# The first query projection and its maxima beside the last chunk's minimum, values and context sums, in banks of their own

## The chip, the cores and the metric

The kernel runs on one core of a Trainium2 chip. The metric is the time of one execution on the device in microseconds (us); lower is better. The engines are TensorE (PE; its weight loads are PEld), VectorE (DVE), ScalarE (ACT), GpSimd (POOL) and SyncE (SP, which issues most DMAs). They run side by side, each with an instruction stream of its own, and meet at semaphores. PE writes its results into PSUM, eight banks of 512 fp32 values in each of 128 partitions.

## The reference

Two blocks, each with a residual and a layer norm, over x of 16 batches, 1024 rows and 256 columns. The first is attention with random features (16 heads of width 16, 64 features each), the second an attention over 64 chosen groups of 16 rows per batch.

```python
def softmax_kernel(data, proj, is_query):
    data_n = data * d ** (-0.25)
    dd = jnp.einsum('bhnd,md->bhnm', data_n, proj)
    diag = 0.5 * jnp.sum(data_n * data_n, axis=-1, keepdims=True)
    stab = jnp.max(dd, axis=-1, keepdims=True) if is_query else jnp.max(dd)
    return ratio * (jnp.exp(dd - diag - stab) + KERNEL_EPS)
...
qf = softmax_kernel(q, proj, is_query=True)
kf = softmax_kernel(k, proj, is_query=False)
k_sum = jnp.sum(kf, axis=-2)
d_inv = 1.0 / jnp.einsum('bhnm,bhm->bhn', qf, k_sum)
context = jnp.einsum('bhnm,bhnd->bhmd', kf, v)
out = jnp.einsum('bhnm,bhmd,bhn->bhnd', qf, context, d_inv)
...
x = _layernorm(x + attention(x))
x = _layernorm(x + ffn(x))
```

The maximum of the keys runs over everything (all batches, heads and rows), so no key feature is final before the last key is seen. The maximum of a query is that of its own row and head.

## The kernel before

The 16384 rows are worked in 32 chunks of 512 rows (NC = 32; two chunks are a batch), in two phases.

The first phase (step1 of each engine) makes, chunk by chunk, the key projection on PE, its split into a high and a low part by ACT and DVE, four feature units (feature_unit: 12 matmuls of 256 columns each into a pair of banks, with a maximum by DVE and an exponential by ACT behind each), and, one chunk late (the half of step1 called back), what depends on that chunk's maximum: cmin_row and scales spread the chunk's minimum over the partitions, DVE writes it into ncs and makes the arguments warg, ACT makes their exponential, PE the values (vproj), DVE their products vw, and PE the context sums (context_sums, 64 fp32 matmuls of two passes), which DVE copies to ctxs and sums to csum. In the loop all this runs beside the front half of the next chunk. After the last chunk there is no next one: step1(NC, front=False) runs the back half of chunk 31 by itself.

Between the phases come the products that need weights alone (the value bias, L1223, into bo2; the value sums, L1231, into svs), the minimum over all chunks (nstab) and the scales fscale, the sums per batch (bsum), and the projection of the first query chunk (query_first, L1213), which waits for all exponentials of the keys.

The second phase (step2; run_steps writes steps 0 to 6 out, runs six turns of a loop of four steps each and writes the last out) takes the query chunks. A step on PE has three query units, a num/den group of the chunk before, the fourth unit, the bias matmuls (L1267, L1270) once DVE has the four row maxima (rowmax, L846), the projection of the next query, and further on the feature pairs (L1285), which wait for the bias rows that SP sends out to memory and in again in another layout. In step 0 nothing of an earlier chunk is there yet. The units go to bank pairs by Q_PAIR: 0 and 1, 2 and 3, and again.

SP loads the splits of the query chunks (load_split, L296): that of chunk 0 when the values of chunk 30 are done, of chunk 1 when those of chunk 31 are, of chunk 2 when the projection of query 0 is.

Of the kernel before, what the change touches and what calls it, by code (L numbers as in the profile page):

```python
# [28 lines left out]
ALU = mybir.AluOpType  # L29
# [24 lines left out]
def performer_kernel(nc, x, xt, wq, wk, wv, wvs, wo, proj, cols, rows, fq, fk, fv, fo, consts, out):  # L54
    ctx = ExitStack()
    with ctx:
# [3 lines left out]
        def sem(name):  # L60
# [111 lines left out]
            kcp kcs kcd k1r k1d k2d css cst csd csr csa  # L172
# [73 lines left out]
        Q_PAIR = [0, 2, 0, 2]  # L246
        Y_BANK = [TB, NB]
# [225 lines left out]
        def _(act):  # L473
# [63 lines left out]
            step1(NC, 0, 0, front=False)  # L537
# [137 lines left out]
            query(0, 0, 1)  # L675
            squares(0)
# [3 lines left out]
            act.wait_ge(s["cxe"], NC)  # L680
# [32 lines left out]
        def _(dve):  # L713
# [75 lines left out]
            step1(NC, 0, front=False)  # L789
            dve.wait_ge(s["c_load4"], 16 * 6)  # L790
            dve.wait_ge(s["c_load3"], 16 * 10)
            dve.tensor_reduce(nstab[:], ncs[:], AX, ALU.min).then_inc(s["nst"], 1)
            dve.wait_ge(s["xsd"], NC)
            xs2 = xsum[:].rearrange("p (b k) g -> p g b k", k=CPB)
            dve.tensor_tensor(xsb[:], xs2[:, :, :, 0], xs2[:, :, :, 1], ALU.add).then_inc(s["xsbd"], 1)

            def query(n, par, o):
# [5 lines left out]
            query(0, 0, 1)  # L803
            dve.wait_ge(s["bo_ready"], 1)
            dve.tensor_tensor(bo2[:], bank[:, FB, 0:E], bo2[:], ALU.add).then_inc(s["bo_done"], 1)
            dve.wait_ge(s["svr"], 1)
            dve.tensor_scalar(svs[:].rearrange("p b g -> p g b"),
                              bank[:, MB, 0:4 * B].rearrange("p (g b) -> p g b", b=B),
                              colsb[:, 6:7], EPS, ALU.add, ALU.mult).then_inc(s["svd"], 1)
            dve.wait_ge(s["fsc"], 1)  # L810
            dve.wait_ge(s["cxe"], NC)
            dve.tensor_tensor(csum[:], csum[:], fscale[:].unsqueeze(2).to_broadcast([P, NC, 4]),
                              ALU.mult).then_inc(s["css"], 1)
            dve.wait_ge(s["css"], 1)
            cs2 = csum[:].rearrange("p (b k) q -> p b k q", k=CPB)
            dve.tensor_tensor(bsum[:], cs2[:, :, 0, :], cs2[:, :, 1, :], ALU.add).then_inc(s["cst"], 1)
            dve.wait_ge(s["cst"], 1)
            dve.wait_ge(s["svd"], 1)
            dve.scalar_tensor_tensor(bsum[:], svs[:], float(M), bsum[:], ALU.mult, ALU.add).then_inc(s["csd"], 1)
# [22 lines left out]
            def rowmax(c, t):  # L842

                dve.wait_ge(s["add"], T * c + t + 1)
                b = Q_PAIR[t]
# [101 lines left out]
            def step2(i, r):  # L947
# [11 lines left out]
                if k.a:  # L959
                    rowmax(c, 2)  # L960
                    rowmax(c, 3)
                if k.b:
                    bcheck(d, 1)
                    bnum(d, 1)
                if k.a:
                    bias(c)
                if k.q:
                    query(k.n, k.npar, 0)
                    query(k.n, k.npar, 1)
# [108 lines left out]
        def _(pe):  # L1078
# [131 lines left out]
            step1(NC, 0, front=False)  # L1210


            def query_first():  # L1213
                pe.wait_ge(s["stage_free"], 3)
                pe.wait_ge(s["ed"], T * NC)
                query(0, 0, 0, 0)
                query(0, 0, 0, 1)

            pe.wait_ge(s["c_load3"], 16 * 10)
            pe.wait_ge(s["c_load4"], 16 * 6)  # L1220
            pe.wait_ge(s["cxe"], NC)
            for g in range(EH):
                last = pe.matmul(bank[:, FB, 0:E], bvrep[:, g, :], wos[:, g, :], start=g == 0, stop=g == EH - 1)  # L1223
            last.then_inc(s["bo_ready"], 1)


            pe.wait_ge(s["xsbd"], 1)
            pe.wait_ge(s["cxe"], NC)
            for q in range(4):
                for g in range(EH):  # L1230
                    last = pe.matmul(bank[:, MB, q * B:(q + 1) * B], wvsum[:, g, q * P:(q + 1) * P], xsb[:, g, :],  # L1231
                                     start=g == 0, stop=g == EH - 1)
            last.then_inc(s["svr"], 1)
# [12 lines left out]
            def query_unit(c, par, t):  # L1246

                if t == 0:
                    pe.wait_ge(s["aqL"], 2 * c + 2)
                    pe.wait_ge(s["aqsq"], 2 * c + 2)  # L1250
                    need(pe, "be", 4 * c - 1)
                elif t == 1:
                    need(pe, "be", 4 * c)
                else:
                    pe.wait_ge(s["amx"], T * c + t - 1)
                unit1(Q_PAIR[t], t, kq[par][:, 0:EH, :], kq[par][:, EH:2 * EH, :]).then_inc(s["add"], 1)

# [127 lines left out]
            def k1(b, f3_b):  # L1385
                pe.wait_ge(s["kcd"], b + 1)
                pe.wait_ge(s["svd"], 1)
                if f3_b is not None:
                    pe.wait_ge(s["f5l"], f3_b + 1)
                elif b == 1:  # L1390
                    pe.wait_ge(s["p2d"], 2)
# [44 lines left out]
            def step2(i, r):  # L1436
# [57 lines left out]
            query_first()  # L1494
            pe.wait_ge(s["sc1"], 2)
            pe.wait_ge(s["bo_done"], 1)
# [154 lines left out]
```

## Time and profile before

| | |
|---|---|
| median of 3 runs | 1249.06 us (1242.39 to 1250.2) |
| profiled execution | 1247.49 us |
| its span in the profile | 1245.7 us |
| PE, DVE, ACT, POOL busy | 91%, 71%, 61%, 33% of the span |
| first phase ends about | 420 us |

The span is the time from the first to the last instruction in the profile; the execution's own time is a little longer. Times of the rows further down count from the span's start. A busy share is a mean over both phases. In the chain of waits each piece is work that had to end for the end to come when it came; "issue" is time in which the engine waited for nothing that the profile shows.

### The profile page before, as it was taken

What the parts mean: (1) busy time and instruction counts of PE and PEld (TensorE: products, weight loads), DVE (VectorE), ACT (ScalarE), POOL (GpSimd) and SP (SyncE); (2) the same over time, 40 slices, a digit from 0 to 9 for tenths busy, and PEclk for the clock granted to TensorE, in tenths of its full rate; (3) what the DMA queues carried; (4) which work ended last, traced back from release to release, by engine and by line L of the source; (5) the groups of instructions that cost most, each with busy time, mean ns of one, the idle gap of its engine ahead of it and who ended that gap; (6) DMA issues with size and microseconds to landing.
All of it is one profiled execution on the core that took longest, in us unless ns stands there. A gap on an engine that the chain in (4) does not pass through costs nothing.

```text
span 1245.7 us, 35226 instructions
## 1 busy us (share of the span) xinstructions
PE 1136.0 (91%) x14064; PEld 823.3 (66%) x14064; DVE 885.8 (71%) x1860; ACT 764.7 (61%) x1240; POOL 408.7 (33%) x437
## 2 busy tenths in 40 slices
PE   8999999999999778999899889989989989998885
PEld 7788888888888655565565556655656655655653
DVE  5677676777777455767877777776787787688675
ACT  5776767767777336665665665665566565566441
POOL 3112121212112022234444344345255255344322
PEclk9999999999999989999999999999999999999997
DMA  7433334243433223123132322322321421420112
GB/s 279 139 118 128 124 112 140 101 152 101 140 113 132 92 88 115 59 69 127 69 98 93 107 91 95 109 91 66 138 91 62 142 91 57 147 91 23 47 35 67
DMA packets 59149, 128.85 MB, mean 103 GB/s; under 512 B 4112, under 2 KB 45584, under 8 KB 50912
## 3 DMA queue, kind: packets, MB, share of 16 engines
q1 hardware_dynamic: 58176, 125.27, 30.0%
q0 software_dynamic: 784, 2.43, 0.6%
q8 instruction: 31, 0.51, 0.2%
q10 hardware_dynamic: 144, 0.52, 0.1%
q14 instruction: 14, 0.11, 0.0%
HBM read 73.68 MB, written 54.53 MB: 103 GB/s over the span
## 4 chain that ended last, share of the span: by engine, by line
PE 64%; DVE 21%; POOL 5%; issue 4%; DMA 3%; ACT 1%; SPq 0%; DVEq 0%; ACTq 0%; POOLq 0%
PE bank L1092 11%; PE bank L1317 8%; PE bank L1081 7%; DVE stab L846 6%; PE bank L1082 6%; PE bank L1083 6%; PE bank L1303 6%; PE bank L1168 5%; DVE bst L941 3%; PE bank L1285 3%; PE bank L1352 2%; DVE bst L922 2%; DVE vw L883 2%; DVE vw L877 2%; POOL ef L414 2%
## 5 line engine op out<-in xcount | busy, mean ns | idle before, releaser
L1092 PE MATMUL bank<-pbH,kq 64*128 64x256 f32 x2048 | 233.2, 300 | 39.2 <-DVE stab L846 33.0
L1092 PEld LDWEIGHTS bank<-pbH,kq 64*128 64x128 f32 x2048 | 173.1, 188 | 112.0 <-DVE stab L846 68.2
L598 ACT ACTIVATE e<-bank 128x1024 f32<-128x1024 f32 x128 | 124.1, 1021 | 130.4 <-PE bank L1289 130.4
L519 ACT ACTIVATE ef<-bank,negc 128x1024 f32<-128x1024 f32 x128 | 142.6, 1115 | 72.9 <-DVE negc L736 71.9
L846 DVE TENSOR_REDUCE stab<-bank 128x16 f32<-128x1024 f32 x128 | 153.2, 1215 | 26.1 <-PE bank L1092 26.0
L736 DVE TENSOR_REDUCE negc<-bank 128x1 f32<-128x1024 f32 x128 | 150.8, 1219 | 3.6 <-PE bank L1092 2.3
L1092 PE MATMUL bank<-pbN,kq 64*128 64x256 f32 x1024 | 145.6, 281 | 0.0
L1317 PE MATMUL bank<-wos,oT 128*128 128x256 f32 x496 | 120.6, 387 | 2.6 <-POOL oT L395 2.6
L395 POOL TENSOR_TENSOR oT<-vw 128x512 f32<-128x512 f32 x63 | 80.9, 1284 | 104.4 <-DVE vw L883 54.7
L799 DVE SCALAR_TENSOR_TENSOR kq<-bank,colsb,kq 128x512 fp32r<-128x512 f32 x64 | 48.1, 751 | 87.5 <-ACT kq L551 87.5
L364 POOL COPY xsum<-xsp 128x2 f32 (+1 forms) x31 | 5.7, 185 | 307.8 <-ACT xHL L491 307.8
L1317 PEld LDWEIGHTS bank<-wos,oT 128*128 128x128 f32 x496 | 92.0, 192 | 20.8 <-POOL oT L395 7.1
L1092 PEld LDWEIGHTS bank<-pbN,kq 64*128 64x128 f32 x1024 | 98.7, 189 | 0.0
L1303 PE MATMUL bank<-e,denS 128*32 128x512 f32 x504 | 70.5, 633 | 16.4 <-DVE vw L883 16.4
L381 POOL TENSOR_TENSOR rstd<-rstd,mhalf 128x4 f32<-128x4 f32 x32 | 32.4, 1014 | 159.9 <-DVE rstd L907 159.9
L627 ACT ACTIVATE ef<-ef,nmr,rstd 128x256 f32<-128x256 f32 x124 | 67.2, 589 | 20.7 <-POOL ef L414 20.6
L1081 PE MATMUL bank<-wvH,xHL 128*128 128x256 f32 x256 | 78.1, 305 | 0.0
L551 ACT ACTIVATE kq<-bank,colsb 128x512 fp32r<-128x512 f32 x64 | 44.0, 688 | 54.2 <-PE bank L1083 54.2
L375 POOL TENSOR_TENSOR xr<-xs,bo 128x1024 f32<-128x1024 f32 x32 | 76.3, 2384 | 0.0
L760 DVE TENSOR_TENSOR vw<-bank,vw 128x256 f32<-128x256 f32 x128 | 45.4, 418 | 42.5 <-ACT vw L504 42.5
L365 POOL TENSOR_TENSOR xHL<-xs,xHL 128x1024 fp32r<-128x1024 f32 x31 | 73.7, 2378 | 0.0
L1083 PE MATMUL bank<-wvH,xHL 128*128 128x256 f32 x256 | 72.3, 282 | 0.0
(196 smaller groups left out, 2662.3 us busy)
## 6 DMA issues: line engine op xcount, KB each, us to landing
xsplit<-xHL SPq DMA_DIRECT2D x32, 1024.0 KB, 4.8
xHL<-xsplit SPq DMA_DIRECT2D x32, 1024.0 KB, 4.9
xs<-in_x SPq DMA_DIRECT2D x32, 512.0 KB, 6.0
xs<-in_xt SPq DMA_DIRECT2D x31, 512.0 KB, 5.6
out<-ef SPq DMA_DIRECT2D x15, 1024.0 KB, 9.2
bias_rows<-bhl SPq DMA_DIRECT2D x32, 128.0 KB, 1.7
bst<-bias_rows SPq DMA_DIRECT2D x128, 16.0 KB
out<-ef SPq DMA_DIRECT2D x2, 512.0 KB, 3.0
```

Of the source, the lines that this page charges most:

```text
L375: pl.tensor_tensor(xr[par][:], xs[par][:], bo2[:].unsqueeze(1).to_broadcast([P, T, E]), ALU.add).then_inc(s["axr"], 1)
L395: pl.tensor_tensor(oT[:, g, :], nrec[g], rden[g], ALU.mult).then_inc(s["bot"], 1)
L519: act.activation(ef[par][:, t, :].rearrange("p (g e f) -> p e g f", g=EH, e=2), bank[:, b:b + 2, :].rearrange("p e (g f) -> p e g f", g=EH ...
L598: act.activation(e2[g][:, 2 * jj:2 * jj + 2, :], bank[:, 2 * jj:2 * jj + 2, :], ACT.Exp).then_inc(s["be"], 1)
L736: dve.tensor_reduce(negc[par][:, t:t + 1], bank[:, b:b + 2, :].rearrange("p e f -> p (e f)"), AX, ALU.max, negate=True).then_inc(s["negd"], 1)
L846: dve.tensor_reduce(stab[:, t].rearrange("p (g w e h) -> p w e g h", w=2, e=2, h=4)[:, 0], bank[:, b:b + 2, :].rearrange("p e (g h m) -> p ...
L1081: pe.matmul(dst, wH, vH, start=start, stop=False)
L1082: pe.matmul(dst, wH, vL, start=False, stop=False)
L1083: return pe.matmul(dst, wL, vH, start=False, stop=stop)
L1092: last = pe.matmul(bank[:, b + e, cols_], k_[h_, g, rows_], p_[h_, :], start=n == 0, stop=n == 2)
L1303: last = pe.matmul(bank[32 * j:32 * j + 32, bk, :], m[:, g, 32 * j:32 * j + 32], e2[g][:, j, :], start=True, stop=True)
L1317: last = pe.matmul(bank[:, Y_BANK[n], (t % 2) * E:(t % 2 + 1) * E], oT[:, g, t * P:(t + 1) * P], wos[:, g, :], start=g == 0, stop=g == EH - 1)
```

## The change

Four things are done.

- PE projects query 0 right behind the last feature unit of chunk 31, as soon as the exponentials of its first two units are there (banks 0 and 1), and only then takes up chunk 31's minimum, values and scales. The value bias and the value sums follow (in free columns of banks 6 and 7), then step 0.
- The first query's units go to banks 0, 1 and 4, 5 (FIRST_Q_PAIR), as 2 and 3 hold chunk 31's values.
- The context sums of chunk 31 move on PE into step 0, between the fourth unit and the bias matmuls. DVE takes them up (last_context) behind the row maxima, and makes the sums per batch behind the bias.
- DVE and ACT follow in order: DVE makes the minimum over the chunks ahead of the values' products, the query's low parts between the two; ACT writes the query's high parts ahead of the last exponential of the arguments.

The sums and the products themselves stay as they are. The diff, cut to what matters:

```diff
         Q_PAIR = [0, 2, 0, 2]
+        FIRST_Q_PAIR = [0, 4, 0, 4]
+
+        def q_bank(c, t):
+            return (FIRST_Q_PAIR if isinstance(c, int) and c == 0 else Q_PAIR)[t]
...
 # ScalarE
-            step1(NC, 0, 0, front=False)
...
             query(0, 0, 0)
             query(0, 0, 1)
+            step1(NC, 0, 0, front=False)
+            act.wait_ge(s["dTr"], NC)
             squares(0)
...
-            act.wait_ge(s["cxe"], NC)
             kcopy(0)
...
 # VectorE
-            step1(NC, 0, front=False)
+            dve.wait_ge(s["crr"], NC)
+            dve.tensor_reduce(crow[:], bank[96:97, SB, P:2 * P], AX, ALU.min).then_inc(s["crd"], 1)
...
-            dve.tensor_reduce(nstab[:], ncs[:], AX, ALU.min).then_inc(s["nst"], 1)
             dve.wait_ge(s["xsd"], NC)
             xs2 = xsum[:].rearrange("p (b k) g -> p g b k", k=CPB)
             dve.tensor_tensor(xsb[:], xs2[:, :, :, 0], xs2[:, :, :, 1], ALU.add).then_inc(s["xsbd"], 1)
+            dve.wait_ge(s["cbd"], NC)
+            dve.tensor_copy(ncs[:, NC - 1:NC], bank[:, XB, CB:CB + 1]).then_inc(s["ncl"], 1)
+            dve.scalar_tensor_tensor(
+                warg[:].rearrange("p (t h) -> p t h", h=H),
...
+            dve.wait_ge(s["ncl"], 1)
+            dve.tensor_reduce(nstab[:], ncs[:], AX, ALU.min).then_inc(s["nst"], 1)
...
             query(0, 0, 0)
             query(0, 0, 1)
+            for t in range(T):
+                if t == 0:
+                    dve.wait_ge(s["wd"], NC)
+                dve.wait_ge(s["vr"], 2 * (NC - 1) + t // 2 + 1)
+                dve.tensor_tensor(
+                    vw[:, t, :, 0:D],
...
             dve.wait_ge(s["bo_ready"], 1)
-            dve.tensor_tensor(bo2[:], bank[:, FB, 0:E], bo2[:], ALU.add).then_inc(s["bo_done"], 1)
+            dve.tensor_tensor(bo2[:], bank[:, SB, E:2 * E], bo2[:], ALU.add).then_inc(s["bo_done"], 1)
...
+            def last_context():
+                dve.wait_ge(s["cxr"], NC)
+                dve.tensor_copy(ctxs[:, NC - 1, :], bank[:, XB, 0:E])
+                dve.tensor_reduce(csum[:, NC - 1, :], bank[:, XB, 0:E].rearrange("p (q m) -> p q m", m=M), AX,
+                                  ALU.add).then_inc(s["cxe"], 1)
+
+            def batch_sums():
+                dve.wait_ge(s["fsc"], 1)
+                dve.wait_ge(s["cxe"], NC)
...
                 if k.a:
                     rowmax(c, 2)
                     rowmax(c, 3)
+                if isinstance(c, int) and c == 0:
+                    last_context()
...
                 if k.a:
                     bias(c)
+                if isinstance(c, int) and c == 0:
+                    batch_sums()
...
 # TensorE
-            step1(NC, 0, front=False)
...
-            pe.wait_ge(s["cxe"], NC)
+            def value_bias():
...
+                pe.wait_ge(s["crd"], NC)
...
+            def value_sums():
...
+                pe.wait_ge(s["wargd"], NC)
...
                 elif t == 1:
                     need(pe, "be", 4 * c)
+                    if isinstance(c, int) and c == 0:
+                        pe.wait_ge(s["ed"], T * NC)
...
-                unit1(Q_PAIR[t], t, kq[par][:, 0:EH, :], kq[par][:, EH:2 * EH, :]).then_inc(s["add"], 1)
+                unit1(q_bank(c, t), t, kq[par][:, 0:EH, :], kq[par][:, EH:2 * EH, :]).then_inc(s["add"], 1)
...
             def k1(b, f3_b):
...
+                if isinstance(b, int) and b == 0:
+                    pe.wait_ge(s["cxe"], NC)
...
                 if k.f3 is not None:
                     f3(k.f3)
+                if isinstance(c, int) and c == 0:
+                    pe.wait_ge(s["svd"], 1)
+                    context_sums(NC, 0)
+                    pe.wait_ge(s["bo_done"], 1)
                 if k.a:
                     bias(c, k)
...
-            query_first()
+            pe.wait_ge(s["stage_free"], 3)
+            pe.wait_ge(s["ed"], T * (NC - 1) + 2)
+            query(0, 0, 0, 0)
+            query(0, 0, 0, 1)
+            cmin_row(NC)
+            vproj(NC, 0, 0)
+            scales(NC)
+            for t in range(1, T):
+                vproj(NC, 0, t)
+            value_bias()
+            value_sums()
             pe.wait_ge(s["sc1"], 2)
-            pe.wait_ge(s["bo_done"], 1)
             run_steps(pe, step2)
```

## Rows read from the trace of the kernel before

**Rows 1.** The page's first part: busy us (share of the span) and instructions.

```profile
PE 1136.0 (91%) x14064; PEld 823.3 (66%) x14064; DVE 885.8 (71%) x1860; ACT 764.7 (61%) x1240; POOL 408.7 (33%) x437
```

**Rows 2.** Windows by stage: length, busy of PE, PEld, DVE, ACT, POOL, clock, DMA.

```profile
300.00:400.00 100.00, 100.00 (x1810) 86.13 (x1810) 72.12 (x135) 71.26 (x103) 18.86 (x16) 1.00 0.37 126
400.00:430.00 30.00, 24.09 (x483) 21.02 (x471) 15.71 (x34) 12.23 (x13) 1.28 (x1) 0.94 0.36 124
430.00:450.00 20.00, 13.56 (x115) 11.07 (x118) 10.21 (x18) 6.68 (x12) 3.67 (x3) 0.91 0.23 76
```

**Rows 3.** Chain of waits through the seam: start, duration (us), engine, tile, line.

```profile
409.36 1.75 PE bank L1092 x24
...
413.32 2.55 issue
...
416.32 2.88 PE bank L1092 x14
...
420.69 0.38 PE bank L1115 x2
...
421.39 0.12 PE bank L1082
...
421.98 0.31 PE bank L1121 x2
...
423.04 1.07 ACT vw L504
...
424.13 1.43 DVE vw L760 x4
...
425.60 2.09 PE bank L1168 x125
...
428.62 1.10 PE bank L1223 x4
429.72 1.69 PE bank L1231 x16
...
432.42 0.23 PE bank L1082
...
434.99 0.76 DVE kq L799
...
435.77 0.70 ACT sq L557
...
436.61 2.90 PE bank L1092 x24
...
443.21 0.64 PE bank L1267 x16
...
444.77 1.70 DMA bias_rows<-bhl
```

**Rows 4.** Windows at the seam, columns as in rows 2: the clock stands third last.

```profile
417.00:418.90 1.90, 1.90 (x22) 1.88 (x18) 1.12 (x2) 0.00 (x0) 0.00 (x0) 0.50 0.03 9
...
438.00:439.50 1.50, 1.50 (x15) 1.21 (x12) 1.22 (x1) 0.00 (x0) 1.35 (x3) 0.50 0.32 126
```

**Rows 5.** Timeline at the seam, ACT and DVE: start, duration, line, operation, count.

```profile
420.48 1.11 ACT L519 ACTIVATE ef<-bank,negc 128x1024 f32<-128x1024 f32 x1 [0.17 <-DVE negc L736]
...
438.26 4.89 DVE L846 TENSOR_REDUCE stab<-bank 128x16 f32<-128x1024 f32 x4 [0.74 <-PE bank L1092]
```

**Rows 6.** Chain of waits in the second phase: num/den groups of 16 matmuls.

```profile
668.79 3.59 PE bank L1303 x16
...
765.22 1.93 PE bank L1303 x16
...
1051.09 3.58 PE bank L1303 x16
```

**Rows 7.** The page's DMA queues (code packets) and issues (us to landing).

```profile
q8 instruction: 31, 0.51, 0.2%
...
xHL<-xsplit SPq DMA_DIRECT2D x32, 1024.0 KB, 4.9
```

More of the change, by code:

```diff
@@ L171, in performer_kernel @@
             aqp aqH aqsq aqL add amx abr abH abL bwr axr
-            kcp kcs kcd k1r k1d k2d css cst csd csr csa
+            kcp kcs kcd k1r k1d k2d ncl css cst csd csr csa
             bdd be bnr bln brc brt bru bna bot byr bz bst bve bve0 brs brs0 bx1 plr pld p2r p2d
@@ L795, in _ @@
             dve.tensor_tensor(xsb[:], xs2[:, :, :, 0], xs2[:, :, :, 1], ALU.add).then_inc(s["xsbd"], 1)
+            dve.wait_ge(s["cbd"], NC)
+            dve.tensor_copy(ncs[:, NC - 1:NC], bank[:, XB, CB:CB + 1]).then_inc(s["ncl"], 1)
+            dve.scalar_tensor_tensor(
+                warg[:].rearrange("p (t h) -> p t h", h=H),
+                bank[:, XB, 256:384].rearrange("p (t h) -> p t h", h=32)[:, :, 0:H],
+                bank[:, XB, CB:CB + 1],
+                negc[1][:].unsqueeze(2).to_broadcast([P, T, H]),
+                ALU.subtract, ALU.add).then_inc(s["wargd"], 1)
+            dve.wait_ge(s["ncl"], 1)
+            dve.tensor_reduce(nstab[:], ncs[:], AX, ALU.min).then_inc(s["nst"], 1)
             def query(n, par, o):
@@ L803, in _ @@
             query(0, 0, 1)
+            for t in range(T):
[4 more added lines that the diff above has]
+                    vw[:, t, :, 0:D],
+                    bank[:, VB + t // 2, (t % 2) * E:(t % 2 + 1) * E].rearrange("p (h d) -> p h d", d=D),
+                    vw[:, t, :, D:2 * D], ALU.mult).then_inc(s["vd"], 1)
             dve.wait_ge(s["bo_ready"], 1)
-            dve.tensor_tensor(bo2[:], bank[:, FB, 0:E], bo2[:], ALU.add).then_inc(s["bo_done"], 1)
+            dve.tensor_tensor(bo2[:], bank[:, SB, E:2 * E], bo2[:], ALU.add).then_inc(s["bo_done"], 1)
@@ L806, in _ @@
             dve.wait_ge(s["svr"], 1)
             dve.tensor_scalar(svs[:].rearrange("p b g -> p g b"),
-                              bank[:, MB, 0:4 * B].rearrange("p (g b) -> p g b", b=B),
+                              bank[:, XB, CB + 16:CB + 16 + 4 * B].rearrange("p (g b) -> p g b", b=B),
                               colsb[:, 6:7], EPS, ALU.add, ALU.mult).then_inc(s["svd"], 1)
[L810 to L819, printed above, removed]
+            def last_context():
[3 more added lines that the diff above has]
+                                  ALU.add).then_inc(s["cxe"], 1)
@@ new lines, in batch_sums @@
+            def batch_sums():
+                dve.wait_ge(s["fsc"], 1)
+                dve.wait_ge(s["cxe"], NC)
+                dve.tensor_tensor(csum[:], csum[:], fscale[:].unsqueeze(2).to_broadcast([P, NC, 4]),
+                                  ALU.mult).then_inc(s["css"], 1)
+                dve.wait_ge(s["css"], 1)
+                cs2 = csum[:].rearrange("p (b k) q -> p b k q", k=CPB)
+                dve.tensor_tensor(bsum[:], cs2[:, :, 0, :], cs2[:, :, 1, :], ALU.add).then_inc(s["cst"], 1)
+                dve.wait_ge(s["cst"], 1)
+                dve.wait_ge(s["svd"], 1)
+                dve.scalar_tensor_tensor(bsum[:], svs[:], float(M), bsum[:], ALU.mult, ALU.add).then_inc(s["csd"], 1)
@@ L844, in rowmax @@
                 dve.wait_ge(s["add"], T * c + t + 1)
-                b = Q_PAIR[t]
+                b = q_bank(c, t)
                 dve.tensor_reduce(stab[:, t].rearrange("p (g w e h) -> p w e g h", w=2, e=2, h=4)[:, 0],
@@ L1209, in _ @@
             step1(NC - 1, 1)
-            step1(NC, 0, front=False)
[L1213 to L1220, printed above, removed]
-            pe.wait_ge(s["cxe"], NC)
[L1222 to L1229, printed above, removed]
-                for g in range(EH):
-                    last = pe.matmul(bank[:, MB, q * B:(q + 1) * B], wvsum[:, g, q * P:(q + 1) * P], xsb[:, g, :],
-                                     start=g == 0, stop=g == EH - 1)
-            last.then_inc(s["svr"], 1)
+            def value_bias():
+                pe.wait_ge(s["c_load3"], 16 * 10)
+                pe.wait_ge(s["c_load4"], 16 * 6)
+                pe.wait_ge(s["crd"], NC)
+                for g in range(EH):
+                    last = pe.matmul(bank[:, SB, E:2 * E], bvrep[:, g, :], wos[:, g, :], start=g == 0, stop=g == EH - 1)
+                last.then_inc(s["bo_ready"], 1)
+            def value_sums():
+                pe.wait_ge(s["xsbd"], 1)
+                pe.wait_ge(s["wargd"], NC)
+                for q in range(4):
+                    for g in range(EH):
+                        last = pe.matmul(bank[:, XB, CB + 16 + q * B:CB + 16 + (q + 1) * B],
+                                         wvsum[:, g, q * P:(q + 1) * P], xsb[:, g, :], start=g == 0, stop=g == EH - 1)
+                last.then_inc(s["svr"], 1)
             def query(n, par, i, o):
```

## The prediction

> **What bounds the kernel now.** I read the page first. PE is busy for 91% of the span and DVE for 71% [rows 1], but that is a mean over two phases with different limits, so the second view is the windows by stage. In 300 to 400 us, in the loop of the first phase, PE is busy for 100.00 of 100 us: there the matmuls themselves are the limit. In 400 to 430 it is busy for 24.09 of 30 us and in 430 to 450 for 13.56 of 20 [rows 2]: 12.4 us of idle PE at the seam between the phases, and the seam is where the edit lies. The third view is the chain of waits through the seam [rows 3]; read it from top to bottom. After the last feature unit of chunk 31 (the row of 2.88 us at 416.32, so up to 419.20) no engine has a queue of ready work: the chain hops from DVE's minimum to cmin_row on PE (420.69), to the scales (421.98), ACT's exponential (423.04), DVE's four products (424.13), PE's context sums (425.60 for 2.09), DVE's copy and sum, the value bias and value sums (428.62 and 429.72), and only then the query projection, ACT, DVE and ACT again (up to 436.47), the first query unit (436.61), the four row maxima and the bias matmuls at 443.21. From 419.20 to 443.21 are 24.0 us for two pieces of work that do not need each other. That is the stretch in which the change must pay. The fourth view is PE's granted clock: 0.50 in 417.0 to 418.9, behind the stop of 2.55 us at 413.32, and 0.50 again in 438.0 to 439.5, behind the idle time before 436.61 [rows 3, 4]. These are the 1.2 GHz level.
>
> **The change part by part.** The order of the PE stream sets the sum, so I walk along it with prices of before.
>
> *Query projection first.* Its waits: the split input of chunk 0 (that load is issued after chunk 30's values, before the seam, and a load of its kind lands in 4.9 us [rows 7]), and the exponentials of units 0 and 1 of chunk 31, which come before those of units 2 and 3; the last of all starts at 420.48 [rows 5]. So PE starts at 419.20. It is 12 matmuls of 512 columns at 0.23 us [rows 3], 2.76 us, and I add 0.2 because the clock is still at the half level for the first few tenths [rows 4]: up to 422.15.
>
> *cmin_row, values and scales behind it.* Before, cmin_row ran at 420.69, as soon as the minimum was there. Now it stands behind the projection and starts at 422.15: 1.45 us later. This is what the overlap costs the last chunk. Then 0.38 for it, 24 matmuls of 256 columns at 0.12 (2.88), 0.31 for the broadcast and about 0.28 for the transpose [rows 3]: 3.85 us, up to 426.0.
>
> *Value bias and value sums,* 1.10 and 1.69 us [rows 3], move ahead of the units: up to 428.8. Their conditions are early: the minimum's row (about 422.9) and the new arguments (about 424.4).
>
> *Do DVE and ACT keep up?* ACT ends the last exponential of chunk 31 at 421.6 (420.48 plus 1.11, [rows 5]), writes the two high parts of the query (0.70 each by the squares of the same size [rows 3]) up to 423.0 and stands at the wait for the arguments until 424.4; behind that wait are its squares and the batch scales. The exponential takes 1.07 [rows 3], so 425.5. DVE after the arguments: the minimum over chunks (about 0.2), then two low parts at 0.76 [rows 3], up to 426.1; ACT's squares then end at 426.9. The first unit needs them at 428.8. So 1.9 us of cover; if it were gone, DVE would set the start, and the gain shrinks by what the lows are late. DVE's four products (1.43, [rows 3]) follow up to 427.6, then the addition for bo2 and the scaling of the value sums, about 0.4 and 0.3; the latter waits for 428.8 and ends at 429.2, ahead of the first row maximum. These cost nothing.
>
> *Units and maxima.* Two units take 1.75 us at the full clock [rows 3], one 0.9. Before, two took 2.90 at the half level [rows 3, 4]; in the new order PE has worked without a stop since 419.20, so I take the full clock. First unit 428.8 to 429.7; then DVE's four maxima are the limit, 4.89 us together [rows 5]: up to 434.6. Banks 4 and 5 for units 1 and 3 keep clear of the values in 2 and 3.
>
> *The last context sums* now stand behind unit 3 on PE. Unit 3 waits for the second maximum (429.7 + 2.45 = 432.15) and ends at 433.05, and 2.09 us of context sums [rows 3] end at 435.15. The bias matmuls behind them wait for the fourth maximum, 434.6, so the sums lie under the maxima but for 0.5 us. Their evacuation on DVE (a copy and a sum over 256 columns; a product over as many took 1.43 / 4 = 0.36, [rows 3], so some 0.8 for both) falls into the time in which PE makes the bias and ACT copies it, 443.21 to 444.4 before; the batch sums, about 0.8 us, lie after the bias, where DVE then only waits for ACT's next query.
>
> *Sum.* The bias matmuls start at 435.15 in place of 443.21: 8.05 us earlier. What follows (bias rows out and in again by DMA, from 444.77 on [rows 3]) keeps its order and shifts as a whole. Bounds: 8.6 if the context sums disappear wholly under the maxima; 5 or less if one stop of the kind at 413.32 is added, below.
>
> **Code loading.** PE stopped for 2.55 us at 413.32 with 16 of the 128 context matmuls still to come and no wait in the program there; the view calls it issue time [rows 3]. The program comes in 31 packets, 0.51 MB [rows 7], some 16 KB each, and this is the first straight code behind a loop. The change leaves what lies ahead of that point alone, so I keep this stop. The Trainium skill, Runtime: NRT & Kernel Launch, Instruction fetch mechanics, says that an engine's sequencer fetches the next block while the present one runs, and that a taken branch out of what it holds makes it wait. By that rule the new order, which has no new branch, adds no stop, and the sum stays 8.05; by the row as a price for one more block that comes late it would be about 4.4. The stop is a rival below.
>
> **The rivals.**
> A, another block of code late. PE now runs without the pauses in which blocks could come early, and two loads of 1 MB (chunk 1, chunk 2) start together when the values are done, about 426, because the projection is already through. Price: 2.55, and two units at the half level behind it, 2.90 against 1.75, so 3.7 in all [rows 3]: gain 4.4, 1243.1. Against it: elsewhere in the seam the chain has no such stop.
> B, the DMA. The two loads land one after the other, 4.9 each [rows 7]: 435.8 if nothing overlaps. The bias rows now go out at about 436.7 (8.05 before 444.77). If the loads run 2 us longer they push that round trip (1.70 for its first half, [rows 3]) back by 2: gain 6 or less, 1241.5 to 1244. The next projection, at 436, needs only the first load, at 431.
> C, slower: the clock in the later steps. In the loop of the second phase a group of 16 num/den matmuls takes 1.93 us at 765.22 but 3.59 at 668.79, and 3.58 at 1051.09 [rows 6]: three such groups, one in every second turn of the loop of four steps, each 1.66 us dearer. A shift of 8 us places the steps otherwise against whatever the chip goes by. If the chip starts its watch with the kernel, six turns could hold none (5.0 us won) or six (5.0 lost). Five more groups than before eat the gain; it needs 13, two and more per turn, to be slower by 1%: 1247.49 - 8.05 + 13 x 1.66 = 1261. Against it: a late group lengthens its turn by 1.66 us and so moves the next steps by itself, and the trace shows one in two turns, never two running. The Trainium skill, TensorE: Matmul & The Clock Gate, What's actually happening, says that the activity watch runs freely and is not restarted by a kernel; by that rule an 8 us shift decides nothing and the groups spread alike in both kernels, as my forecast has it.
> D, more than I count: the code is packed otherwise, and the stop at 413.32 with its half clock (3.7) vanishes: gain 11.8, 1235.7.
>
> **How the numbers follow.** The profiled execution took 1247.49 us with a span of 1245.7; the median of the runs is 1249.06, 1.6 above. The sum gives 1239.4 from the one and 1241.0 from the other, and I say 1240.2. Chances: forecast 0.70, A 0.11, B 0.08, C 0.05, D 0.06. Range: from 1247.49 - 8.6 - 5.0 = 1234 to 1247.49 - 4.4 + 5.0 = 1248; it holds A, B and D and leaves out C and the ends, under 2 in 10. One per cent is 12.5 us, about what a measurement of this kernel tells from no change. Faster by more than that needs D or fewer dear groups on top of the sum: 0.11. Slower by more than 1% is the far part of C: 0.03. Within 1%: 0.86.
>
> **What would show it.** In the profile after: the query projection right behind the last feature unit, about 419; cmin_row about 1.5 us later than 420.69; the first query unit at about 429 at the full clock and four maxima without a gap; the last context sums between unit 3 and the bias matmuls; the bias at about 435; the granted clock at its half level no longer before the bias. The forecast is wrong if PE shows issue time of 2 us between 429 and 436 (A), if the bias rows' round trip is longer than before (B), or if the bias is 8 us early and the end is not (C).

## The result and the profile after

| | before | after |
|---|---|---|
| median | 1248.97 us (20 runs, 1240.62 to 1257.67) | 1239.80 us (20 runs, 1233.84 to 1245.01) |
| profiled execution, its span | 1247.49, 1245.7 | 1238.81, 1237.0 |

The ratio is 0.9927 with an interval of 0.9907 to 0.9947: 9.2 us between the medians, 8.7 between the profiled executions. Faster by 0.7%, so within 1%.

The lines have moved: a feature or query unit is L1128 (L1092 before), the context sums L1204, the key or query projection and the values L1117 to L1119, the value bias L1252, the value sums L1260, the row maxima L878, the bias L1298 and L1301, the pairs L1316, a num/den group L1334. First the page of after, busy time and the queue that loads code, against [rows 1, 7].

```profile
PE 1134.2 (92%) x14064; PEld 820.5 (66%) x14064; DVE 885.5 (72%) x1860; ACT 765.3 (62%) x1240; POOL 409.4 (33%) x437
...
q8 instruction: 31, 0.51, 0.2%
```

The same work with as many instructions, in fewer microseconds. Next the windows of after, with the columns of [rows 2] (the clock stands third last); the last is the stretch at the half level.

```profile
400.00:430.00 30.00, 26.97 (x438) 23.41 (x427) 18.43 (x39) 16.17 (x21) 4.18 (x4) 1.00 0.37 131
430.00:450.00 20.00, 16.69 (x256) 11.16 (x258) 7.89 (x18) 7.31 (x10) 1.29 (x1) 0.83 0.37 133
...
442.40:449.20 6.80, 6.25 (x37) 2.63 (x36) 0.39 (x2) 3.42 (x4) 0.00 (x0) 0.51 0.30 106
```

The two stretches of the seam have 6.3 us of idle PE in place of 12.4. The chain of waits of after (start, duration, what), beside [rows 3], and further down the dear num/den groups, beside [rows 6]:

```profile
409.87 1.75 PE bank L1128 x24
...
413.82 2.55 issue
...
416.83 1.63 PE bank L1128 x24
418.46 0.43 PE bank L1117
...
421.40 0.31 PE bank L1151 x2
...
425.34 0.86 PE bank L1252 x4
426.20 1.69 PE bank L1260 x16
427.89 0.93 PE bank L1128 x12
...
432.23 1.99 PE bank L1204 x118
...
434.39 0.33 PE bank L1298 x10
...
435.71 1.69 DMA bias_rows<-bhl
...
440.70 0.97 PE bank L1316 x9
...
446.01 3.39 PE bank L1334 x16
...
565.13 3.60 PE bank L1334 x16
...
756.28 3.60 PE bank L1334 x16
...
947.47 3.58 PE bank L1334 x16
...
1138.62 3.58 PE bank L1334 x16
```

Read the starts. From the unit row of 24 matmuls in front of the seam to the bias matmuls it was 33.85 us (409.36 to 443.21, [rows 3]) and is now 24.52 (409.87 to 434.39): 9.33 less. 8.08 of it lie behind the last feature unit (443.21 - 419.20 = 24.01 before, 434.39 - 418.46 = 15.93 after). The other 1.25 lie ahead of it: the stop of 2.55 us is still there, but in this execution the units behind it ran at the full level, 1.63 where they took 2.88. The shift is kept to the end: from the bias to the end of the span it is 802.5 us before and 802.6 after. As the unit row in front of the seam starts 0.51 us later in after, the spans differ by 8.08 + 1.25 - 0.51 - 0.12 = 8.70 us.

The timeline of after, DVE and ACT, shows the cover that the prediction counted on (start, duration, line, operation, count).

```profile
424.64 1.25 ACT L561 ACTIVATE sq<-bank,colsb 128x512 f32<-128x512 f32 x2
...
428.84 4.66 DVE L878 TENSOR_REDUCE stab<-bank 128x16 f32<-128x1024 f32 x4 [0.58 <-PE bank L1128]
434.43 0.42 DVE L837 COPY ctxs<-bank 128x256 f32<-128x256 f32 x1 [0.93 <-PE bank L1204]
```

ACT's squares are done at 425.9, 2.0 us before the first unit needs them. The four maxima run without a gap to 433.50; then DVE waits 0.93 us for the context sums.

### The profile page after: what moved, and what is told of

The parts are those of the page before. It is cut to its first block, busy times and chain, and to the rows that moved or that the text cites. A ratio compares the mean times of both kernels' runs of the same rounds, so it can differ in the third digit from the quotient of the medians.

```text
span 1237.0 us, 35226 instructions
## 1 busy us (share of the span) xinstructions
PE 1134.2 (92%) x14064; PEld 820.5 (66%) x14064; DVE 885.5 (72%) x1860; ACT 765.3 (62%) x1240; POOL 409.4 (33%) x437
## 4 chain that ended last, share of the span: by engine, by line
PE 65%; DVE 21%; issue 5%; POOL 4%; DMA 3%; ACT 1%; SPq 0%; DVEq 0%; ACTq 0%; POOLq 0%
PE bank L1128 11%; PE bank L1348 8%; PE bank L1117 7%; PE bank L1118 6%; PE bank L1119 6%; PE bank L1334 6%; DVE stab L878 6%; PE bank L1204 5%; DVE bst L973 3%; PE bank L1316 3%; PE bank L1383 2%; DVE bst L954 2%; DVE vw L915 2%; DVE vw L909 2%; PE bank L1465 2%
## 5 line engine op out<-in xcount | busy, mean ns | idle before, releaser
L1128 PE MATMUL bank<-pbH,kq 64*128 64x256 f32 x2048 | 230.6, 298 | 37.0 <-DVE stab L878 33.7
L1128 PEld LDWEIGHTS bank<-pbH,kq 64*128 64x128 f32 x2048 | 170.8, 186 | 110.7 <-DVE stab L878 69.5
L878 DVE TENSOR_REDUCE stab<-bank 128x16 f32<-128x1024 f32 x128 | 153.1, 1215 | 28.5 <-PE bank L1128 28.5
L1128 PE MATMUL bank<-pbN,kq 64*128 64x256 f32 x1024 | 144.3, 278 | 0.0
L1128 PEld LDWEIGHTS bank<-pbN,kq 64*128 64x128 f32 x1024 | 97.2, 186 | 0.0
L1334 PE MATMUL bank<-e,denS 128*32 128x512 f32 x504 | 71.5, 641 | 16.3 <-DVE vw L915 16.3
L1117 PE MATMUL bank<-wvH,xHL 128*128 128x256 f32 x256 | 78.1, 305 | 0.0
L1118 PE MATMUL bank<-wvL,xHL 128*128 128x256 f32 x256 | 72.2, 282 | 0.0
L1119 PE MATMUL bank<-wvH,xHL 128*128 128x256 f32 x256 | 72.2, 282 | 0.0
```

Of the source, the lines that this page charges most:

```text
L1117: pe.matmul(dst, wH, vH, start=start, stop=False)
L1118: pe.matmul(dst, wH, vL, start=False, stop=False)
L1119: return pe.matmul(dst, wL, vH, start=False, stop=stop)
L1128: last = pe.matmul(bank[:, b + e, cols_], k_[h_, g, rows_], p_[h_, :], start=n == 0, stop=n == 2)
L1334: last = pe.matmul(bank[32 * j:32 * j + 32, bk, :], m[:, g, 32 * j:32 * j + 32], e2[g][:, j, :], start=True, stop=True)
```

## The experiments

The theory: the gain is the order of PE's stream alone. The projection with its tail on ACT and DVE lies under chunk 31's back half (part one), the context sums lie under the maxima (part two); the separate banks pay nothing by themselves, and a third gain, on the clock, comes from PE not standing still. Rivals: the banks are what matters; one of the parts is worth nothing; the gain is the clock's alone. "Seam" is below the distance that was 33.85 and 24.52 above.

### Part two undone: context sums ahead of the first unit

```diff
             value_bias()
             value_sums()
+            pe.wait_ge(s["svd"], 1)
+            context_sums(NC, 0)
...
-                    pe.wait_ge(s["svd"], 1)
-                    context_sums(NC, 0)
```

> The changed kernel, but the context sums of chunk 31 stand ahead of the first query unit again, and DVE evacuates them ahead of the row maxima. Theory 1 (PE's own work is the bound through the seam; the sums lie under the maxima only in the new place): the first unit comes about 2.0 us later than in the changed kernel (10.1 in place of 8.1 us behind the end of the query projection's matmuls at 421.40 plus 6.5), bias matmuls 2.0 us later, total about 1242, a gain of about 7 of the 9. Rival 1 (the gain is the query projection alone, the place of the context sums is worth nothing): the bias comes no later than in the changed kernel, total 1240.

1245.34 us (10 runs), ratio to before 0.9987 (0.9959 to 1.0015). The chain:

```profile
428.38 2.06 PE bank L1204 x125
430.44 1.63 PE bank L1128 x23
432.07 2.36 issue
...
434.75 1.24 DVE stab L880
...
439.10 1.08 PE bank L1298 x16
```

The first unit starts 2.55 us later than in after (430.44 for 427.89), of which 2.06 are the sums. The expectation had 2.0 for the bias and 1242 in all. But then PE stops for 2.36 us inside the second unit with no wait of the program there, and runs at the half level from about 436 on. The seam is 29.15, 4.6 longer than in after. The size was missed because the price of an order is not the sums alone: a stop such as rival A feared did come here, and in after it did not. That the stop goes with the place of the code and not with this order is shown further down, by the same order with a shorter loop.

### Part one undone: the projection behind the value sums

```diff
-            query(0, 0, 0, 0)
-            query(0, 0, 0, 1)
             cmin_row(NC)
...
             value_bias()
             value_sums()
+            query(0, 0, 0, 0)
+            query(0, 0, 0, 1)
```

and the same move on ACT and DVE.

> The changed kernel, but the query projection stands behind the values and the value sums again, on PE, ACT and DVE; the context sums stay between the fourth unit and the bias. Theory 1: ACT and DVE's work on the query (0.7, 0.75 and 0.7 us behind the last projection) is uncovered again, and PE idles 1.5 us for the minimum; bias matmuls 4 to 5 us later than in the changed kernel, with the first units at the half clock, total about 1244. Rival 2 (the place of the projection does not matter since PE has the same work in the seam either way): bias within 1.5 us of the changed kernel, total 1240 to 1241.

1245.06 us (10 runs), ratio 0.9991 (0.9956 to 1.0025). The chain:

```profile
418.38 1.72 issue
420.10 0.59 PE bank L1151 x2
...
425.97 0.86 PE bank L1252 x4
...
431.40 0.70 ACT kq L555
...
433.74 1.00 PE bank L1128 x12
...
440.61 0.49 PE bank L1298 x16
```

PE has nothing while DVE makes the minimum (1.72 us), and the projection's tail on ACT and DVE stands on the path again before the first unit at 433.74. The seam is 31.06, 6.5 longer than in after. But not all of it is the order: PE was at the half level (0.50 in the windows) from about 417.8 to 424.4. It fell behind the stop of 2.53 us at 413.51 and before the 1.72 us of idle time, so this idle time is not what lowered it. It shows in the two matmuls of L1151 (0.59 for 0.31), and from cmin_row to the value bias it is 5.87 us (425.97 - 420.10) where after has 3.94; with 0.26 on the units ahead (1.88 for 1.62) that is 2.2 us. The other 4.3 at most are the order, within the 4 to 5 that were expected; part one is the larger one. In both of these runs the gain in the median is lost; their intervals still hold the 4.7 and 2.8 us by which the seams are shorter than before's.

### The banks alone

```diff
-        FIRST_Q_PAIR = [0, 4, 0, 4]
+        FIRST_Q_PAIR = [0, 2, 0, 2]
...
                         pe.wait_ge(s["ed"], T * NC)
+                        pe.wait_ge(s["vd"], T * NC)
```

> The changed kernel, but the first query's units use banks 0 to 3 as every later query does, and unit 1 waits for the four value products that free banks 2 and 3. Theory 1: the products end at about 426.3 and unit 1 starts at about 428.8, so the wait costs nothing: bias and total as in the changed kernel to 0.3 us, 1240. Rival 3 (the banks of their own are what makes the overlap possible): unit 1 waits, the bias comes 1 us or more later, 1241 or more.

1239.85 us (10 runs), ratio 0.9954 (0.9927 to 0.9981), the time of after. Its chain has the first unit at 427.92 and the bias rows at 435.91, where after has 427.89 and 435.71. DVE is through with the values 2.5 us before the second unit starts (its last four products in after run from 424.90 to 426.31, the second unit from 428.82), so "banks of their own" is in the change but carries nothing of the gain.

### The clock alone: spare matmuls in the kernel before

Nine matmuls of 512 columns, whose result nothing reads, stand ahead of the first unit of before.

```diff
             query_first()
+            for _ in range(9):
+                pe.matmul(bank[:, DN, :], wsplit["wq"][0][:, 0, 0:P], wsplit["wq"][0][:].rearrange("p a e -> p (a e)"),
+                          start=True, stop=True)
```

> The kernel before with nine spare matmuls of 512 columns into an idle bank between the query projection and the first unit, to keep PE busy there. It measures the part of the gain that is the clock of the first units. Theory 1: the granted clock is 1.00 in the first two units, they take 1.75 in place of 2.90 us, but the maxima stay the limit, so the bias comes 0.7 to 0.9 us earlier than in the kernel before; total about 1248. Rival 4 (the clock is most of the gain): bias 3 us or more earlier, total 1246 or less. If the clock stays at 0.50, the idle time ahead of the units is not what lowers it.

1249.14 us (10 runs), ratio 1.0016 (0.9984 to 1.0047): not to be told apart from before. Its chain:

```profile
441.20 0.99 PE bank L1092 x12
...
442.21 4.67 DVE stab L846 x4
...
446.92 0.64 PE bank L1267 x16
```

From the first unit to the bias it is 5.72 us in place of 6.60 [rows 3], so the clock at the units is worth 0.9 of the gain at most. In this execution the half level behind the stop lasted from 417.3 to 427.5, far longer than in the profile of before, and the seam was 37.3. That made the time as a whole inconclusive.

### After, once more

> The changed kernel once more, beside the kernel before on the same chip, with the granted clock of every run. Theory 1 (the seam is 8 us shorter whatever the clock does): at equal mean clock the changed kernel is 7 to 8 us faster. Rival 4 (a good part of the measured 9 us is that the changed kernel meets the half clock less often): at equal mean clock it is only 4 to 5 us faster, and its runs scatter less than those of before.

1239.94 us (9 runs) against 1245.07 for before (18 runs): ratio 0.9939 (0.9917 to 0.9961). The profiled execution has a seam of 24.31 and again the full level at the projection. After repeats itself to 0.1 us in the median; it is before whose median has moved, by 3.9 us. The mean granted clock of every execution says where. Medians at some of its values, over all runs whose clock is on record (82 of before, 29 of after; us, number of runs):

```text
clock    before        after
0.977    1251.9 (11)   -
0.981    1247.2 (8)    1240.6 (4)
0.982    1244.5 (13)   1240.3 (13)
0.984    1243.0 (5)    1237.9 (3)
0.986    1240.2 (5)    -
```

Before runs anywhere from 0.973 to 0.987, and a thousandth of mean clock goes with some 1.3 us ((1251.9 - 1240.2) / 9). At like clock after is 4.2 to 6.6 us faster, and its nine runs here lie within 4.3 us where the 18 of before spread over 13. That is below the 7 to 8 of the first theory and nearer to the rival's 4 to 5: by this table part of the 9 us is that after spends less time at the half level. Why it is less than the seam's 8.08 is argued and not shown: part of the half level of before lay inside its seam (some 6.8 us, about 416.2 to 419.6 and 436.7 to 440.1) and is gone, so two kernels with a like mean clock do not have like clocks outside the seam. The stretch behind the stop varies: 3.4 us in the profile of before, 10.2 in the one with spare matmuls, whose code is the same up to there. That the scatter of before's runs comes from it is not shown.

### Further in the same direction: context sums behind the next projection

```diff
-                if isinstance(c, int) and c == 0:
-                    pe.wait_ge(s["svd"], 1)
-                    context_sums(NC, 0)
...
                 if k.q:
                     query(k.n, k.npar, k.ni, 1)
+                if isinstance(c, int) and c == 0:
+                    pe.wait_ge(s["svd"], 1)
+                    context_sums(NC, 0)
```

> The changed kernel, but the last context sums (and DVE's sums behind them) stand behind the bias matmuls and the next query's projection, in the time in which PE waits for the bias rows to come back (2.5 us idle before 440.70). Theory 1 (PE's work is the bound up to the bias): the bias starts about 1.8 us earlier, at the fourth maximum (about 432.6 counted as in the changed kernel), and of it 1.4 to 1.8 us stay at the first feature pairs; total 1238 to 1238.5. Rival 1 (the DMA trip and what is queued behind the projection take it back): the first feature pairs come no earlier, total 1240. If a block of code comes late behind the 256 instructions of the sums, it is slower than the changed kernel.

1236.43 us (10 runs), ratio 0.9921 (0.9891 to 0.9951). The chain (lines one lower than in after):

```profile
429.33 0.93 PE bank L1127 x12
...
430.28 4.66 DVE stab L878 x4
...
435.08 0.64 PE bank L1297 x16
...
438.89 2.02 PE bank L1203 x125
...
441.83 0.41 PE bank L1425 x2
442.24 0.90 PE bank L1315 x9
```

From the first unit to the bias 5.75 us in place of 6.50: the 0.9 us by which the sums stick out of the maxima are gone but for a step of 0.14, and not the 1.8 that were expected. The pairs come no earlier for it, as the rival had it: from the first unit to the pairs it is 12.91 us (12.81 in after), as the transposes of batch 0's contexts (L1425) now wait for the context sums right in front of them. So they were moved behind the first pairs too:

```diff
-                if k.ctx is not None:
+                if k.ctx is not None and not (isinstance(c, int) and c == 0):
                     k1(k.ctx, k.f3)
...
                     pairs(c, par, ci, 0, k.q)
+                if isinstance(c, int) and c == 0:
+                    k1(k.ctx, k.f3)
```

> The kernel with the last context sums behind the next query's projection, and with the transposes of batch 0's contexts (which have to wait for these sums' evacuation) behind the first feature pairs in place of ahead of them. Theory 1: the first pairs no longer wait for the sums but only for the bias rows: about 1 us earlier than with the transposes ahead, 28.5 us in place of 29.4 behind the diagonal matmuls of chunk 31 at the full clock; total 1235 to 1236. Rival: DVE's blocks of the contexts and the matmuls behind them come late, and the num/den group starts no earlier: 1236.5.

1238.64 us (10 runs), ratio 0.991 (0.9878 to 0.9941). The chain:

```profile
441.26 0.39 PE bank L1425 x2
...
442.71 1.89 PE bank L1434 x8
...
446.60 3.25 PE bank L1333 x16
```

The num/den group starts where it did (446.60, after 446.01, with bias at 433.50 and 434.39): what was won ahead of the pairs is given back to the matmuls over the sums per batch (L1434) behind them, as the rival had it; 1235 to 1236 was expected. The variant before this one was run again:

> The kernel with the last context sums behind the next query's projection once more, for its interval. As measured before: 1236 to 1237, with the granted clock a little higher than in the changed kernel; the rival that the first 10 runs were luck would have it at 1239 to 1240.

1239.07 us (12 runs), ratio 0.9928 (0.99 to 0.9955). Its first median of 1236.43 was mostly scatter. Against after's 0.9927 and 0.9939 neither variant is shown to be better.

### The stop of 2.55 us: where does it sit?

If the stop belongs to the first straight code behind PE's loop of the first phase, one turn written out behind a loop one turn shorter should move it out of the seam, and the same work is done.

```diff
-            with pe.Fori(1, NC // 2 - 1) as i:
+            with pe.Fori(1, NC // 2 - 2) as i:
                 step1(2 * i + 1, 1)
                 step1(2 * i + 2, 0)
+            step1(NC - 3, 1)
+            step1(NC - 2, 0)
             step1(NC - 1, 1)
```

> The changed kernel with PE's loop of the first phase one turn shorter and that turn written out: same work, but the straight code begins two chunks, about 25 us, earlier and its blocks of code end elsewhere. Code theory: the stop of 2.5 us at 413.8 goes to the corresponding place near 388, and none is left in the seam. Rival (the stop comes from the load of 1 MB that starts at 409.9): the stop stays near 414. Total within 1 us of the changed kernel either way.

1264.3 us (4 runs), ratio 1.0127 (1.0086 to 1.0169): 24 us slower than after, with no more work. The page's row of code packets, and the chain in the loop of the second phase:

```profile
q8 instruction: 80, 1.31, 0.4%
```

```profile
680.49 3.60 issue
...
782.46 2.87 issue
...
1083.65 2.89 issue
```

The 2.55 us did leave the seam, which is 22.27 here (412.08 to 434.35): the chain has 1.19 us of issue at 388.14, where the stop was expected, and 0.84 and 0.82 at 402.90 and 417.88, the last of them still in the seam. The rival, a stop that comes from a load and stays near 414, falls. But 80 packets of code are fetched in place of 31, and PE stops about every 101 us, once per turn of the second phase's loop, where after has no stop beyond 1.1 us. The long stops stand at the head of a turn, right behind the branch back. With part two undone on top of it:

> The kernel with the context sums ahead of the first unit, in which PE stopped for 2.36 us behind the second unit, now also with PE's loop one turn shorter, so that the blocks of code end elsewhere. Code theory: the stop moves away from the units or to another place; without it the bias comes 2.0 to 2.2 us later than in the changed kernel in place of 4.7, and the total is about 1242 in place of 1245. Rival (the stop belongs to the order of the work, a wait that the profile does not show): it stays between the second and the third unit.

1264.38 us (5 runs), ratio 1.0128 (1.0088 to 1.0167). The stop inside the second unit is gone too, and the seam is 24.23, 1.96 longer than with the loop alone shortened: the true price of context sums ahead of the units is the 2.0 us of the sums; the rest of the 4.6 above was the stop and its clock. The total was missed for the same refetching.

Is it the written-out turn that costs, or where the code behind it comes to lie? Twenty matmuls of 16 columns at the start of PE's program, 80 PE instructions whose result nothing reads, move all that follows, in the kernel with the shorter loop:

```diff
             for _ in range(14):
                 pe.matmul(bank[:, XB, 0:P], zero, zero, start=True, stop=True)
+            for _ in range(20):
+                pe.matmul(bank[0:32, XB, 0:16], zero[:, 0:32], zero[:, 0:16], start=True, stop=True)
```

> The kernel with PE's first loop one turn shorter (1264 us, 72 packets of code), with 20 tiny fp32 matmuls (80 instructions of PE, under 1 us, into an idle bank) added among the zero matmuls at the start, where PE waits for its first input anyway. The written-out turn is 942 instructions, 3.68 blocks of 256; with 80 more it is 3.99 blocks, so the loop of the second phase stands against the blocks as in the changed kernel. Code theory: the packets fall back to about 35 and the 24 us are gone: 1239 to 1240. Rival (the written-out turn itself, or its place, costs the 24 us): 1264 stays.

1244.42 us (10 runs), ratio 0.996 (0.993 to 0.999). The 72 packets of the expectation were 80, as shown above. The page of this kernel, and the waits (in all, times, longest):

```profile
q8 instruction: 35, 0.57, 0.2%
```

```profile
PE bank L1204 <- issue: 6.1, 3, 3.2
```

Twenty of the 24 us are back and the refetching is gone; the rest of what was expected is not, as three stops now fall into context sums (3.17 us at 28.98, 2.59 at 416.56, 0.38 at 438.17). And the same twenty matmuls at the start of after:

> The changed kernel with nothing but the same 20 tiny matmuls at the start. Counted from the records the loop of the second phase is 1712 instructions (6.69 blocks) and lies on 7 blocks; 80 instructions further on it lies on 8. Code theory: the blocks are fetched anew in every turn, 70 packets or so, total about 1264, 24 us slower than the changed kernel, though no work but 1 us ahead of the first input is added. Rival: 1240 to 1241.

1252.4 us (10 runs), ratio 1.0047 (1.0011 to 1.0082), 12.6 us slower than after. Page and chain:

```profile
q8 instruction: 59, 0.97, 0.3%
```

```profile
679.13 4.90 issue
...
781.80 4.26 issue
...
881.38 4.67 issue
```

The place of the code it is, then. The direction came as expected, the size half: in this execution the loop stopped in three of its turns and then no more, which was not explained. Its seam, without the stop, is 21.51 (411.89 to 433.40); a stop of 2.50 us stands at 29.63 instead.

The records of PE say where the stops sit. Count them from the program's start, each loop once, and take the number of the first record behind a stop: 2498 in before and in after, 3010 for the 2.36 us with the context sums ahead, 2498, 3010 and 3522 with the shorter loop, 705, 3520 and 4032 with the padding added to it, 705 in padded after. To within 3 records these are whole multiples of 256 apart, the block of the expectations above. So the stops in straight code fall on ends of blocks, wherever the edit puts these.

## Why the prediction was right, and where not

1240.2 was said, 1239.8 came. That the two agree to 0.4 us is luck: the median of before alone moved by 3.9 us when it was taken again, and 1.25 us of the shorter seam are no part of the sum. The steps are what counts.

*The sum.* From the end of the last feature unit to the bias the prediction had 15.95 us (419.20 to 435.15); the profile has 15.93. The terms differ more than the sum: that it holds to 0.02 is luck too, as errors of up to 0.4 cancel. Projection 2.95 predicted, 2.94 measured, but for another reason: the 0.2 for the half level was not needed, as the clock was at the full level, and the first matmul took 0.43 in place of 0.23. cmin_row, values and scales 3.85, measured 3.94. Value bias and sums 2.79, measured 2.55: the value bias took 0.86 in place of 1.10. In these runs it takes 1.10 where it stands behind a wait (before, and with spare matmuls) and 0.86 behind PE's own work. The maxima 4.89, measured 4.66.

*The term that was mis-sized* is the context sums "under the maxima but for 0.5 us": between the end of the maxima and the bias lie 0.89 us. The sums themselves took from 432.23 to 434.39, 2.16, and were priced nearly right at 2.09; unit 3 took 0.98 for 0.9. What was early were the maxima: 433.50 is 5.61 behind the first unit's start, where the prediction had 5.8, and the bias 6.50 where it had 6.35. The variant with the sums moved on, 0.75 us shorter from unit to bias, confirms it.

*The covers.* The 1.9 us ahead of the first unit was 2.0. cmin_row, which the overlap was to delay by 1.45 us, came 2.94 us behind the last unit (421.40 - 418.46) where it had come 1.49 behind it (420.69 - 419.20): 1.45. What that buys was shown by undoing part one.

*The clock.* The prediction took the full level for the two first units, which came, and the half level behind the stop, which did not. That is 1.25 us of the seam that the sum did not have. It was the luck of the execution: with the same code up to there the two units took 1.62 in the second profile of after, and 2.70 and 2.38 in two of the three with the context sums moved on. What the change did take away is the half level at the first query units. The next stretch of it stayed: 442.3 to 449.1 in after, 7.9 to 14.7 us behind the bias, and 450.3 to 457.2 in before, 7.1 to 13.9 behind it.

*Rival A* (another block of code late) did not happen in after, but its mechanism was shown to be real one edit away: with the context sums ahead, 2.36 us. The argument against it, that the chain had no such stop elsewhere, was too weak; it was decided by how the code lay. No branch was added there either, so no new branch does not mean no new stop. The Trainium skill, Runtime: NRT & Kernel Launch, Instruction fetch mechanics, calls the crossing of a block boundary mostly hidden. Mostly holds in after, with 31 packets and one stop above 1.1 us; the 2.36 and 2.55 us in straight code are the exceptions.

*Rival B* (the loads push the bias rows' round trip back): from bias rows to pairs 5.03 us before (444.77 to 449.80 in the chain of waits) and 4.99 after. It fell.

*Rival C* (more dear num/den groups): four in the loop after, where the prediction read three groups at 1.66 us each before [rows 6]; from 461.90 to 1170.17 before and from 453.07 to 1162.97 after, the same groups in the chain of waits, it is 708.3 and 709.9 us, so the one more cost its 1.6. The tail behind them took 1.5 less (75.5 and 74.0), which was not explained; the end kept the whole shift because the two cancel. The place of the dear groups does move with the kernel, 565, 756, 947 and 1139 in place of 669, 860 and 1051, but their number hardly. From one execution to the next they stayed: 564, 755, 946 and 1137 in the second profile of after. So their place goes with the kernel. The Trainium skill, TensorE: Matmul & The Clock Gate, What's actually happening, has a watch that the kernel does not restart; no run here shows that, and places that come again do not point to it.

*Rival D* (the stop goes, and its half clock): of its 3.7 us the half clock's share came, 1.25, without the stop going; for that it takes a move of the code. Where it left the seam, that was 2.3 to 3.0 us shorter (22.27 and 21.51 for 24.52), and the refetching in the loop took a multiple of that.

## What to carry to other kernels

Where a chain hops over all engines with short work, price the new order as a walk along the engine whose stream is moved, and look for who is ready behind it; the price of such a walk held here, with single terms off by up to 0.4 us that happened to cancel. A new resource that comes with a new order (the banks) need not carry any of the gain: try it by itself. And before a few microseconds are credited to an order, compare the code packets and the issue time of both kernels: a block that falls late, or a loop that comes to lie otherwise, is worth more than the edit.

## What the runs showed of the hardware that was not expected

- Code placement. One turn of PE's first loop written out cost 24 us, 80 instructions at the start of after cost 12.6, and the same 80 in the former gave back 20. The number of code packets (31, 80, 59, 35) goes with it, and so do stops of 2.5 to 4.9 us once per turn of a later loop. The records of PE give 942 instructions for the written-out turn and 1712 for a turn of the second loop. The Trainium skill, Runtime: NRT & Kernel Launch, Instruction fetch mechanics, gives 2048 instructions held for PE, filled in blocks of 256. By those figures, an estimate, 942 and 80 are 2 short of four blocks, so that the padded kernel's second loop lies as after's does, and 1712 are 6.7 blocks, which lie on seven or eight according to the start. With the block ends put where the stops in straight code stand, the same records have the second loop on seven blocks in after (records 5590 to 7300) and with padding and shorter loop (6610 to 8320), and on eight with the shorter loop alone (6532 to 8242) and with padding alone (5669 to 7379): the two on eight are the two that refetch. That eight do not fit beside a block fetched ahead is argued from that, not shown. The Trainium skill says in the same section that only two such lines are held, with 32 KiB beside it, its size for most engines. For PE this trace shows more: a loop of 6.7 blocks ran all its turns with 31 packets for the whole program.
- Straight code can be late as well: 2.53 to 2.82 us behind the first loop in every kernel that kept its place, and 2.36 us in the second unit behind the context sums.
- The time of before follows its mean granted clock, 0.973 to 0.987 and 1255.7 to 1240.1, with no change of the program. After lay between 0.979 and 0.987.
